# Moving one tile's three splits and the filler products at the seam between an attention stage and an expert stage

### What does this kernel compute?

```python
x = layernorm(x + attention(x))                  # x: (16, 512, 128)
a = layer_norm(x) * nw + nb
idx = argmax(softmax(a @ wg))                    # one of 8 experts per token, in token order
slot = rank of the token in its expert, kept if < capacity (1024)
moe = gate * (gelu(a[slots] @ inter_w[e] + inter_b[e]) @ output_w[e] + output_b[e])
rh  = gelu(a @ res_inter_w + res_inter_b)        # 128 -> 512
res = rh @ res_output_w + res_output_b           # 512 -> 128
coef = softmax(a @ res_coef)                     # two weights per token
out = layernorm(x + res * coef[0] + moe * coef[1] + x)   # x enters twice: once inside, once outside
```

### What does the change do?

The amount of work is the same; only its order on three engines changes. On ScalarE `res_high` of batches 0 and 1 moves from the ends of the last two attention steps to later places, and one of the four `res_gelu` of batch 0 moves behind `normalise(NB - 1, 1)`. On VectorE `res_low(0)` moves behind `slots(NB - 3)`, and `res_low(1)` from there to behind `slots(NB - 2)`. On TensorE three instead of two `res_up` of batch 1 stand ahead of the last transposes of attention and the fourth ahead of the last logits, and blocks 1 to 3 of `res_down` of batch 2 move, with the wait for `r_kept`, ahead of `turn(0, 0)`.

```diff
@@ TensorE, end of attention
                 rank(NB - 2, 0)
-                res_up(pe, 1, 1, 0)
-                res_up(pe, 1, 1, 1)
+                for c in range(IC - 1):
+                    res_up(pe, 1, 1, c)
                 turn_xn(NB - 1, 1)
-                res_up(pe, 1, 1, 2)
+                res_up(pe, 1, 1, IC - 1)
                 logits(NB - 1, 1)
-                res_up(pe, 1, 1, 3)
...
-                res_down(pe, 2, 0, 2, 0)
+                for j in range(J):
+                    res_down(pe, 2, 0, 2, j)
@@ ScalarE
-                    if i >= NB - 2:
-                        res_high(act, i - (NB - 2), i - (NB - 2))
                 schedule(act, step)
+                res_high(act, 0, 0)
                 normalise(NB - 2, 0)
                 gate_exp(NB - 3, 1)
                 o_copy(NB - 1, 1)
                 xnT_copy(NB - 2, 0)
-                for c in range(IC):
+                res_high(act, 1, 1)
+                for c in range(IC - 1):
                     res_gelu(act, 0, 0, c)
                 normalise(NB - 1, 1)
+                res_gelu(act, 0, 0, IC - 1)
                 xnT_copy(NB - 1, 1)
@@ VectorE
-                    if i == NB - 1:
-                        res_low(ve, 0, 0)
...
-                res_low(ve, 1, 1)
+                res_low(ve, 0, 0)
                 coefs_after(NB - 3, 1)
                 x_norm(NB - 1, 1)
                 gate(NB - 2, 0)
                 norm_bias(NB - 1, 1)
                 slots(NB - 2, 0)
+                res_low(ve, 1, 1)
                 gate(NB - 1, 1)
@@ TensorE, start of the expert stage
+                pe.wait_ge(r_kept, KEPT)
                 turn(0, 0)
-                for j in range(1, J):
-                    res_down(pe, 2, 0, 2, j)
-                pe.wait_ge(r_kept, KEPT)
```

### What does the profiler show before the change?

The page is one execution under the profiler, slowest core; times in us unless marked ns, Lnnn a source line. Parts: engine busy times, 40 slices in busy tenths (PEclk is TensorE's granted clock), DMA queues, the critical chain, the costliest instruction groups (busy, mean ns, idle before and its releaser), DMA issues. The chain is left out here.

```text
span 427.4 us, 8249 instructions
## 1 busy us (share of the span) xinstructions
PE 404.7 (95%) x2399; PEld 324.9 (76%) x2399; DVE 323.5 (76%) x1142; ACT 302.2 (71%) x615; POOL 287.5 (67%) x299
## 2 busy tenths in 40 slices
PE   8899999999999999989999999999999999999950
PEld 7667777777677777756898888888877899999950
DVE  2695777777788877776439999999992688988770
ACT  3767777877877777777758878878767966666610
POOL 4235588878877777675640666666667399999864
PEclk9999999999999999999999999999999999999995
DMA  7562244343111201400034233423211323433201
GB/s 256 214 226 76 63 167 147 143 144 123 50 54 55 57 32 31 129 8 7 11 99 138 53 88 113 121 60 92 62 39 36 99 75 100 131 117 100 99 25 49
DMA packets 26658, 39.42 MB, mean 92 GB/s; under 512 B 4672, under 2 KB 10177, under 8 KB 26614
## 3 DMA queue, kind: packets, MB, share of 16 engines
q1 hardware_dynamic: 22228, 34.64, 25.1%
q0 software_dynamic: 4096, 4.08, 3.3%
q10 hardware_dynamic: 290, 0.18, 0.1%
HBM read 22.10 MB, written 21.23 MB: 101 GB/s over the span
## 5 line engine op out<-in xcount | busy, mean ns | idle before, releaser
L1107 POOL DMA_INDIRECT moe_dram<-e_out,s_in x64 | 66.8, 1044 | 50.4 <-ACT e_out L1056 34.4
L213 POOL DMA_INDIRECT slots_dram<-rows,slot_all x64 | 63.3, 989 | 37.7 <-DVE slot_all L678 23.2
L178 PEld LDWEIGHTS bank<-res_out,h 128*128 128x128 f32 x480 | 62.2, 191 | 5.0 <-ACT h L164 0.3
L164 ACT ACTIVATE h<-bank,vecs 128x512 f32<-128x512 f32 x64 | 43.1, 683 | 28.4 <-PE bank L159 28.3
L178 PE MATMUL bank<-res_out,h 128*128 128x128 f32 x480 | 63.0, 275 | 0.1
L386 PE MATMUL bank<-probT,x_in 128*128 128x512 f32 x128 | 57.8, 593 | 0.8 <-issue 0.8
L1254 POOL TENSOR_SCALAR res<-y,mean,rs 128x128 f32<-128x128 f32 x64 | 54.2, 857 | 2.7 <-issue 2.3
L537 ACT ACTIVATE prob<-bank,nmax 128x512 f32<-128x512 f32 x64 | 43.8, 687 | 15.9 <-DVE nmax L639 15.9
L1045 ACT ACTIVATE h<-bank,vecs 128x512 f32<-128x512 f32 x64 | 43.9, 689 | 14.1 <-PE bank L994 11.5
L639 DVE TENSOR_REDUCE nmax<-bank 128x1 f32<-128x512 f32 x64 | 43.9, 692 | 9.1 <-PE bank L377 9.0
L1148 DVE TENSOR_TENSOR hL<-h,hH 128x512 fp32r<-128x512 f32 x64 | 45.6, 712 | 2.2
(11 more groups left out here) (168 smaller groups left out, 1023.2 us busy)
## 6 DMA issues: line engine op xcount, KB each, us to landing
slots_dram<-empty_t SPq DMA_DIRECT2D x4, 1056.0 KB, 6.7
s_in<-slots_dram SPq DMA_DIRECT2D x16, 264.0 KB, 2.7
xt_in<-x_T SPq DMA_DIRECT2D x16, 256.0 KB, 3.2
x_in<-x_tok SPq DMA_DIRECT2D x16, 256.0 KB, 2.6
moe_dram<-zero_t SPq DMA_DIRECT2D x4, 1024.0 KB, 5.1
moe<-moe_dram SPq DMA_DIRECT2D x16, 256.0 KB, 2.9
out<-res SPq DMA_DIRECT2D x16, 256.0 KB, 2.1
wi_in<-inter_w SPq DMA_DIRECT2D x8, 256.0 KB, 3.4
```

The lines of the kernel that those rows point to most:

```text
L164: act.activation(h2[:, u, c], psum[c][:], ACT.Gelu_apprx_tanh, bias=res_bias[:, c:c + 1])\
L178: mm = pe.matmul(R, h2[:, u, c, j * P:(j + 1) * P], res_out[:, c], start=False, stop=(c == IC - 1), skip_group_check=True)
L213: po.indirect_dma_start(out=slots_dram, out_offset=bass.IndirectOffsetOnAxis(ap=slot_all[:, b, j:j + 1], axis=0), in_=rows[:, b, j], in_of ...
L1107: po.indirect_dma_start(out=moe_dram, out_offset=bass.IndirectOffsetOnAxis(ap=s_in[:, t % RING, j, D:D + 1].bitcast(U32), axis=0), in_=e_o ...
```

### How long did it take before?

| | before |
|---|---|
| median of 3 runs | 427.09 us (427.07 to 429.28) |
| the profiled execution's own time | 429.28 us |
| its span | 427.4 us |
| mean granted TensorE clock | 0.986 |
| PE busy | 404.7 us (95%) |
| DVE busy | 323.5 us (76%) |
| ACT busy | 302.2 us (71%) |
| POOL busy | 287.5 us (67%) |
| idle of PE from 184 to 224 us by releaser | issue 0.8, ACT `oT` 0.7, DVE `maskb` 0.3, ACT `kept_T` 0.2 |

### Did it help?

The edit cost 0.98% of the run time.

The changed kernel takes 432.3 us (median; 431.31 to 432.37) against 427.09 us before (427.03 to 429.28). The ratio of the two is 1.0098 with a 95% interval of 1.0072 to 1.0125, so it is slower by about 1%. This ratio is worked out over all executions and is not the quotient of the two medians, which is 1.0122. The changed kernel ran 21 times in all in this comparison: five executions lie between 430.17 and 430.43 us, fifteen higher, four of these between 431.12 and 431.83 us and eleven between 432.02 and 432.37 us, and one at 434.56 us. The profiled execution, 431.12 us, is the lowest of the fifteen. The experiments bear on this spread, and explain it in part.

The account below looks back on a forecast made before the run. TensorE was taken to bound the kernel at the seam; a stall of 1.8 us and an uncovered split chain of about 1.5 us delay the first expert product by 3.3 us: 427.1 + 3.3 = 430.4, predicted 430.3 us, range 428.4 to 431.8.

Parts of the forecast that it names:

- the change wins no idle time of TensorE: At the seam, 184 to 224 us: TensorE idles about 2 us in all, and the change wins none of it.
- the products of batch 1 stall for the low part of their operand: Residual branch, from 201.61 us: low part ready only near 203.4 us, so TensorE stalls for 1.8 us.
- the last rank and scatter move back by as much: End of attention: last transposes, logits, rank and scatter move back about 1.8 us, the scatter from 213.75 to about 215.4 us.
- The filler that no longer covers the way to the first expert product: Behind tile 0's transposes: 2.7 us filler covers only a 0.3 us wait; 2.66 us uncovered, first expert product 3.3 us later.
- nothing is given back behind the seam: Expert tiles and residual stage: all follow from the first expert product, so its 3.3 us delay stays in full.
- the seam: Stretch in which the prediction sees TensorE as the bound, 184 to 224 us; traces: first residual product of batch 0 to first expert product.
- the two terms: At the seam: the 1.8 us stall for batch 1's low part and the uncovered split chain of about 1.5 us.
- The way to the other side: Ahead of tile 0's transposes: vanishing waits make up the 1.8 us stall, leaving about 1.5 us, 428.6 us; within 0.5% chance 0.15.

### Why was the prediction right in its sum and missed a term?

The main cause of the measured outcome is that two moves of the change each leave TensorE, which bounds the kernel at this place, idle for about a microsecond and a half, and that behind one of these idle stretches its clock falls to half for about 3 us in many executions. Each part was run by itself. With the filler products ahead of the transposes of tile 0 alone the kernel took 1.58 us longer (428.47 against 426.89 us); with the low part of batch 1 moved alone 1.55 us longer (428.44 us); with the whole change on the same chip 3.35 us longer (430.24 us). In the first measurement most executions lay higher still, with a median of 432.3 us. Their mean clocks fit a fall in each of them, but the falls that were profiled explain only 1.1 to 1.5 of these further 2 us.

**That the change wins no idle time of TensorE: right.** The forecast was that what the freed slots of VectorE could bring forward waits for TensorE or GpSimd anyway. Between the first residual product of batch 0 and the first expert product the one wait that shrinks is that for the tile, 0.3 us; all else in the traces is loss. The stretch ahead of it takes 195.0 to 195.3 us in all profiled executions whose clock rose early, with or without the change's moves of batch 0. Counting only executions without a fall, the two parts add to 3.06 of 3.25 us, so for the other moves about 0.2 us is left, within the scatter of the times.

**That the products of batch 1 stall for the low part of their operand: right, 1.8 us forecast and 1.69 us in the trace.** The split that makes the low part stands behind the slot numbers that need the rank, and the trace shows the row of slot numbers, the split and the first product end to end (199.83, 199.91, 200.64 us). Moved alone, the low part costs 1.48 us of the kernel's time where the clock does not fall.

**That the last rank and scatter move back by as much: right, and of no price of its own.** With the whole change and no fall of the clock, the last rank moves from 9.92 to 11.62 us behind the first residual product, 1.70 us, and the last scatter from 15.79 to 17.48 us, 1.69 us. The tile of slots is loaded later, but no later than TensorE comes to it: with the low part moved alone the transposes of tile 0 waited 0.19 us for the DMA, with the whole change not at all.

**The filler that no longer covers the way to the first expert product: right, 1.5 us forecast and 1.58 us measured with the filler moved alone.** The filler now covers the wait for the tile, which was 0.3 us, instead of the way from the transposes to the first expert product. This way was forecast at 2.66 us and took 2.66 us (218.29 to 220.95 us in the trace with the filler moved alone), of which the trace counts 1.43 us as waits.

**That nothing is given back behind the seam: right.** From the first expert product to the last products, the kernel before takes 188.65 us, and the changed kernel and the experiments take 188.86 to 189.13 us.

**The predicted time: the two terms were right, and the prediction left out the term of the clock.** The forecast was 430.3 us with a range of 428.4 to 431.8 us. The median came out at 432.3 us, above the range; the ratio of 1.0098, which is 431.3 us on 427.09 us, is inside it, and so are the five lower executions (430.17 to 430.43 us). The sum of 3.3 us is the price of the change without a fall of the clock, and hits it: 3.25 us on the chip where the parts were run, and 3.30 us when the stall was filled with extra products. That the measured ratio too lies within the range is in part luck: it rests on how many executions of the first measurement happened to stay low. The prediction priced an idle stretch of TensorE at its length. In this kernel the wait of 1.7 us costs about its length, and in many executions some 3 us at half clock on top: in the profiled executions 1.13, 1.18 and 1.53 us of seam. With the 1.7 us wait filled by 30 products whose results nobody uses, the whole change took 430.01 us in five executions within 0.3 us of each other, and their mean clocks were 0.985 or more; beside it, with the wait left idle, three of six executions took 431.03 to 434.90 us. In kind this agrees with the Trainium skill, TensorE: Matmul & The Clock Gate, section "HAM oscillation — how this bites in real kernels", by which idle stretches between bursts of products take TensorE back to the low clock, so that the next burst starts slow; here 0.50 was granted from 202 to 205 us, behind a wait of 1.69 us. In the page's example the waits between the bursts are 3 to 5 us; here a shorter one was enough in some executions.

**The way to the other side** (the stall made up by waits that vanish) did not happen: with the whole change the seam has both losses in full, 27.50 against 24.24 us.

**What stays open.** The price of a fall is not settled. The profiled executions show 1.1 to 1.5 us of it at the seam, while the median of the first measurement lies 2.0 us above its executions at the lower level, and no execution near 432.3 us was profiled. That a fall is part of it is likely: half a clock for about 3 us in 430 us lowers the mean by 0.003 to 0.004 (an estimate from these rows), and the fifteen executions between 431.12 and 432.37 us have 0.981 to 0.984 where four of the five low ones have 0.987 or 0.988. A second cause may add to it. The profiled execution of the kernel before lost 2.8 us at its start to a clock that rose late, with a mean granted clock of 0.986 that does not show it, and nothing here rules out that some executions of the changed kernel lost time there too. Three executions near 434.5 to 434.9 us were not profiled either. Only the 1.7 us wait was filled; whether the 0.3 us wait and the eleven light products of 24 and 32 columns just ahead of it have a part in the fall was not tried. Why one execution has the fall and the next has not is not shown by any run here.

### What carries over to other kernels?

Ahead of a wait whose end is fixed by another engine, put filler where the longer chain starts, not where the shorter wait is: compare the two gaps that it could cover (here 2.66 us and 0.3 us) before moving it. An operand split that the critical engine needs next must not queue behind work that depends on that same engine's latest result, since the engine then waits for a round trip through its own output. And where the bounding engine is TensorE, price an idle stretch in a dense stage at more than its length, look at the granted clock behind it in steps of a microsecond, and if the gap can't be closed, cheap products in it are worth a trial: here they kept the clock up, but the median went from 428.44 to 428.74 us in one pair of kernels and from 430.57 to 430.01 us in the other, so a gain in time is not shown.

### What did the runs show of the hardware?

Behind a wait of 1.7 us, in a stage that is otherwise full, the granted clock fell to 0.50 for about 3 us, in three of the four profiled executions that have this wait, and in neither of the two in which it is filled with products: once while the wait was just ending (clock 0.77 in the stretch from 200 to 201 us), twice only a microsecond and more after the engine was at work again (1.00 or 0.95 until 202 us, then 0.50 to 0.53). Behind the later waits of 0.96 and 0.47 us there is no fall: the granted clock is 1.00 from 206 to 230 us. The Trainium skill, TensorE: Matmul & The Clock Gate, section "What's actually happening", says that the point at which the clock changes varies from run to run of one kernel, because the monitor runs freely and does not start with it; the profiled executions of the changed kernel, two with a fall and one without, differ from each other in a like way, though no run here shows the reason.

The granted clock that the profile shows is not the whole truth at the very start. In the profiled execution of before it reads 1.00 for the stretch from 8 to 12 us, while products of 512 columns follow each other at 0.43 us, twice the 0.23 us that the same products take later. The spacing of equal products is the safer sign of the clock.

The mean granted clock, a number that every execution has, is a useful hint and not a proof. With the idle wait 0.981 to 0.984 goes with the longer times and 0.985 to 0.988 with the shorter ones. But two executions of the changed kernel at 0.984 took 430.10 and 430.21 us, one at 0.988 with the wait filled took 431.16 us, and the kernel before has 0.984 in 5 of 42 executions that are not slow. The mean also takes in the end of the kernel, where TensorE has run out of work: from 420 us on the granted clock is 0.50 to 0.57 in every profiled execution.
